# First layer: x requested four batches ahead in its preparation; its attention copies the accumulator ahead of the exponential

**Trace summary.** How to read it: one execution, slowest core, us unless ns; L and a number is a source line. 1 busy time by engine, 2 the same in 40 slices (tenths; PEclk the granted TensorE clock), 3 DMA queues, 4 the chain that set the end, 5 groups by cost and what they waited for, 6 DMA issues and landing times. The chain is left out here.

```text
span 2939.8 us, 62390 instructions
## 1 busy us (share of the span) xinstructions
PE 2625.7 (89%) x15822; PEld 1834.9 (62%) x15822; DVE 1896.2 (65%) x4690; ACT 1432.6 (49%) x2301; POOL 1237.3 (42%) x1821
## 2 busy tenths in 40 slices
PE   6759999999999968999957289999999998899998
PEld 4425455545454537999956156666666665799998
DVE  4578888888888822322237578888888885333344
ACT  1236666666666632222235046666666665344433
POOL 0022212121212124554011268888888886355523
PEclk8759999999999988999965589999999999999999
DMA  4583333333333345665269188888888884777765
GB/s 141 145 254 70 61 70 61 69 63 68 60 71 60 71 179 195 209 214 177 70 175 300 34 186 199 193 197 191 197 190 197 190 198 119 206 229 230 219 182 156
DMA packets 462915, 448.25 MB, mean 152 GB/s; under 512 B 84080, under 2 KB 323184, under 8 KB 461552
## 3 DMA queue, kind: packets, MB, share of 16 engines
q1 hardware_dynamic: 408624, 356.57, 49.1%
q0 software_dynamic: 21296, 55.68, 5.4%
q10 hardware_dynamic: 32912, 35.01, 4.7%
HBM read 212.64 MB, written 106.50 MB: 109 GB/s over the span
## 5 line engine op out<-in xcount | busy, mean ns | idle before, releaser
L1336 DVE TENSOR_REDUCE d_maxima<-d_ps_m 128x1 f32<-128x512 f32 x1024 | 676.4, 688 | 110.7 <-PE d_ps_m L1409 101.0
L1308 ACT ACTIVATE normed<-d_ps_s 128x1024 f32<-128x1024 f32 x512 | 503.8, 1022 | 352.8 <-PE d_ps_s L1390 352.8
L1963 ACT ACTIVATE d_probs<-d_ps_s 128x512 f32<-128x512 f32 (+1 forms) x704 | 365.7, 562 | 238.4 <-PE d_ps_s L2162 236.4
L1409 PE MATMUL d_ps_m<-d_k,d_q 96*128 96x512 f32 x1024 | 398.0, 433 | 16.7 <-DVE d_ps_o L1324 16.3
L826 PEld LDWEIGHTS c_ps_y<-c_down,c_hT 128*128 128x128 f32 x3328 | 403.0, 192 | 9.2
L826 PE MATMUL c_ps_y<-c_down,c_hT 128*128 128x128 f32 x3328 | 406.2, 275 | 0.0
L814 PE MATMUL c_ps_h<-c_xT,c_up 128*128 128x256 f32 x1664 | 401.5, 385 | 0.0
L862 POOL DMA_INDIRECT routed<-c_y,c_tags x288 | 277.6, 964 | 290.2 <-DVE c_y L999 216.0
L2053 DVE CUSTOM_DVE_ANT_0 d_masked<-d_ps_m,mask 128x384 f32<-128x384 f32 (+1 forms) x512 | 298.6, 621 | 114.4 <-PE d_ps_m L2187 113.1
L1409 PEld LDWEIGHTS d_ps_m<-d_k,d_q 96*128 96x128 f32 x1024 | 196.3, 192 | 272.8 <-DVE d_maxima L1336 220.9
L1390 PE MATMUL d_ps_s<-d_q,d_k 98*128 98x512 f32 x1024 | 333.3, 408 | 0.0
(11 more groups left out here) (282 smaller groups left out, 3624.7 us busy)
## 6 DMA issues: line engine op xcount, KB each, us to landing
d_qk<-d_parts SPq DMA_DIRECT2D x768, 128.0 KB
c_down<-in_down SPq DMA_DIRECT2D x152, 256.0 KB
d_x<-d_x_parts ACTq DMA_DIRECT2D x192, 128.0 KB, 2.9
c_up<-in_up SPq DMA_DIRECT2D x76, 258.0 KB
c_up<-in_up SPq DMA_DIRECT2D x76, 256.0 KB
c_rows<-slots_in SPq DMA_DIRECT2D x144, 132.0 KB, 2.6
d_q<-q SPq DMA_DIRECT2D x128, 128.0 KB
slots_in<-pads POOLq DMA_DIRECT2D x18, 528.0 KB, 4.3
```

The costliest lines, as they stand in the source:

```text
L1308: act.activation(probs[:, offset % PROBS, 2 * pair:2 * pair + 2, 0:wide], pair_scores(kb, pair), ACT.Exp, scale=L.scale).then_inc(exps, 1)
L1336: dve.tensor_reduce(maxima[:, h, qb:qb + 1], ps_m[r][:, :], AX.X, ALU.max).then_inc(drained, 1)
L1409: mm = pe.matmul(bank[:, 0:wide], q[g][0:M_ROW, h, qb * P:(qb + 1) * P], k[g][0:M_ROW, h, 0:wide], start=True, stop=True)
L1963: act.activation(probs[kb][:, i * heads:(i + 1) * heads, :], ps_s[r][:, 0:heads * wide].rearrange("p (h n) -> p h n", h=heads), ACT.Exp, s ...
```

**Timings so far.**

| What | Value |
|---|---|
| median of 3 runs | 2936.02 us (2935.59 to 2945.23) |
| the profiled execution's own time | 2941.66 us |
| its span in the profile | 2939.8 us |
| busy: TensorE / VectorE / ScalarE / GpSimd | 89% / 65% / 49% / 42% |
| preparation, 52 to 87 us: granted TensorE clock, DMA share | 0.79, 0.52 |
| preparation, 87 to 122 us: granted TensorE clock, DMA share | 0.68, 0.53 |
| attention, 300 to 1000 us: granted TensorE clock, TensorE busy | 1.00, 671.74 of 700 us |
| copies of the accumulator, first to last | 231.3 to 1062.8 us |

**Task.**

```python
xn = _layernorm(x, axis=-1)                       # x: (16, 512, 128)
q = (xn @ Wq + bq).reshape(Bb, Nn, 16, 8)         # k and v likewise
q = jnp.einsum('bnhe,ei->bnhi', q, Wp)            # k likewise
scores = jnp.einsum('bnhi,bmhi->bnhm', q, k) / math.sqrt(8)
attn = jax.nn.softmax(scores, axis=-1)
out = jnp.einsum('bnhm,bmhe->bnhe', attn, v).reshape(Bb, Nn, E)
```

**Change tried.** Preparation: x has four buffers with a semaphore each, in place of two, and SyncE requests four batches at the start and batch b + 4 where it requested b + 2. Attention: in the step in which ScalarE copies the accumulator, the copy and its waits come ahead of both exponentials rather than between them. Nothing else differs.

```diff
+    AHEAD = 4
...
-        x = sb(f"a{l}_x", [P, 2, TPB, P])
+        x = sb(f"a{l}_x", [P, AHEAD, TPB, P])
...
-        x_in = [S(f"x_in{s}") for s in range(2)]
+        x_in = [S(f"x_in{s}") for s in range(AHEAD)]
...
-                    wait(sp, normed, TPB * (b - 1))
-                    sp.dma_start(x[:, b % 2], x_view[b]).then_inc(x_in[b % 2], 16)
+                    wait(sp, normed, TPB * (b - AHEAD + 1))
+                    sp.dma_start(x[:, b % AHEAD], x_view[b]).then_inc(x_in[b % AHEAD], 16)
...
-                load(0)
-                load(1)
+                for b in range(AHEAD):
+                    load(b)
                 for b in range(BATCH):
-                    if b + 2 < BATCH:
-                        load(b + 2)
+                    if b + AHEAD < BATCH:
+                        load(b + AHEAD)
...
-                    dve.wait_ge(x_in[s], 16 * (b // 2 + 1))
+                    dve.wait_ge(x_in[b % AHEAD], 16 * (b // AHEAD + 1))
...
                     _, _, kb, n, u = at(b, offset)
+                    if kb == LAG and inside(u - 1, UNITS):
+
+                        act.wait_ge(pv, TPB * u)
+                        if inside(u - 2, UNITS):
+                            act.wait_ge(filled, item(b, offset + 1 - TPB, TURN)[0] + 1)
+                        act.activation(o[:, :], ps_o[:, :], ACT.Copy).then_inc(o_copied, 1)
                     for pair in range(2):
...
-                        if pair == 0 and kb == LAG and inside(u - 1, UNITS):
-
-                            act.wait_ge(pv, TPB * u)
-                            if inside(u - 2, UNITS):
-                                act.wait_ge(filled, item(b, offset + 1 - TPB, TURN)[0] + 1)
-                            act.activation(o[:, :], ps_o[:, :], ACT.Copy).then_inc(o_copied, 1)
```

More of the change, by code:

```diff
@@ L397, in measure @@
                     s = b % 2
-                    dve.wait_ge(x_in[s], 16 * (b // 2 + 1))
+                    dve.wait_ge(x_in[b % AHEAD], 16 * (b // AHEAD + 1))
                     wait(dve, sd_done, b - 1)
                     for t in range(TPB):
-                        dve.bn_stats(stats[:, s, t, :], x[:, s, t, :]).then_inc(stat, 1)
+                        dve.bn_stats(stats[:, s, t, :], x[:, b % AHEAD, t, :]).then_inc(stat, 1)
                     dve.wait_ge(stat, TPB * (b + 1))
@@ L412, in norm @@
                     for t in range(TPB):
-                        dve.tensor_scalar(xn[:, b, t, :], x[:, s, t, :], mean_var[:, s, t, 0:1],
+                        dve.tensor_scalar(xn[:, b, t, :], x[:, b % AHEAD, t, :], mean_var[:, s, t, 0:1],
                                           rstd[:, s, t:t + 1], ALU.subtract, ALU.mult).then_inc(normed, 1)
```

**Forecast.** The prediction took two successive stages to lie on the path to the end: preparation, with no engine full, and attention, paced by TensorE's matmuls. Gains of 37 + 33 = 70 us gave 2866 us, range 2848 to 2890 us.

**After the run.** The edit saved 2.3% of the run time.

The kernel takes 2868.7 us (median of 4 executions, 2868.16 to 2876.32), against 2935.81 us before (4 executions). The ratio is 0.9771 with a 95% interval of 0.9745 to 0.9797: 67 us, or 2.3%, faster.

A forecast was written before the change was run, and what follows sets the result against it.

The forecast's parts named there:

- The ring behind the wait for x: Preparation: TensorE, ScalarE and VectorE in turn take over at 5.8 us a batch, so 2.8 us of 8.62 is gained.
- How often it gains: Preparation: 2.8 us gained 14 times, 40 us, less 3 us for the TensorE clock: 37 us.
- The clock: Preparation: with less idling TensorE runs mostly at its higher clock; lower-level batches take some 2 us more, 3 us taken off.
- The copy fits into ScalarE's idle time: Attention: the accumulator copy, 0.59 us, moved forward fits into ScalarE's 1.10 us of idle time before the exponential.
- What it is worth: Attention: of TensorE's 35.5 us waiting for the copy over 63 units, 0.56 us each, nearly all returns: 33 us.
- The sum: Whole kernel: 37 us from the preparation plus 33 us from the attention, 70 us gained.
- The way to a slower kernel that the prediction named: Preparation regains only some 10 us at lower clock; attention's copy delays exponentials, 38 us: 2964 us; chance of slower 0.01.

**Why the prediction was right, and where its sizes were off.**

**The main cause.** The kernel became faster because two waits, one in each of two stages that follow one another, set the pace of nearly every round of their stage, and both went. In the preparation VectorE waited about 3.9 us a batch for x; without that the stage, up to the first row maximum of the attention, ended 33.6 us sooner. In the attention TensorE waited once a unit (a batch and four heads) for a copy that stood behind an exponential on ScalarE; without that the stage became 39.0 us shorter. Each part alone gained its own share, 28.9 us with the earlier request alone and 39.0 us with the copy moved alone, against 67.1 us with both. What made x late was the place of its request on SyncE, behind the stores: with two buffers kept, the request moved ahead of the stores and the copy moved as in the change, no wait for x was left either, and the preparation ended at 161.3 us, where four buffers gave 162.6 us.

**The ring behind the wait for x: right.** The prediction did not count the whole wait of 3.9 us as gained, because a ring through TensorE, ScalarE and VectorE would take over at 5.8 us a batch. The period measured is 5.81 us, and the wait that stands there now is VectorE's 1.29 us for ScalarE's rounding, behind TensorE's projection.

**How often it gains: mis-sized.** The term was 14 times 2.8 us, less 3 us for batches at the lower clock: 37 us. It measured 33.6 us. The number of periods was off: before the change VectorE waited 14 times for x, but the first of these waits, for batch 0, stays (2.98 us, then 3.02 us): its request goes out first in both kernels, at 20.06 us. The twelve periods from the fourth normalization to the last went from 104.23 to 72.22 us together, 32.0 us. The three before them gave only 0.4 us: one lost its wait of 2.83 us and became 1.8 us shorter, another became 1.4 us longer, as the router's matmuls and the projection of k took 1.71 and 2.06 us in it rather than 1.24 and 1.10 us. The way from the last normalization to the first maximum gave 1.2 us.

**The clock: its size right, its reason not shown.** The prediction expected mostly the higher level, because TensorE would idle less. Of the twelve periods nine took 5.80 to 5.81 us and three took 6.56, 6.62 and 6.77 us, 2.5 us more in all, where 3 us had been set aside. One of the three in the changed kernel's timeline:

```profile
68.67 1.59 PE L487 MATMUL a_ps_j<-a_xT,wk 128*128 128x512 f32 x2
...
72.01 0.69 DVE L436 TENSOR_TENSOR values<-a_ps_v,first 128x512 f32<-128x512 f32 x1 [0.24 <-PE a_ps_v L504]
```

The projection took 1.59 us rather than 1.10 us, and VectorE had to wait for the values as well. With x ready early, TensorE's idle stretches became shorter (1.65 us before the transposition, where they had been up to 4.57 us), and the granted clock over 87 to 122 us went from 0.68 to 0.90. But the three slower batches followed idle stretches of 1.64 and 1.65 us, as long as those ahead of batches at the full level, so these rows do not show what lowered the clock in them. In the stretches of the changed kernel around that batch the granted clock (the third column from the end) is 1.00, the level of 2.4 GHz, and then 0.69, an average over both levels:

```profile
55.00:68.00 13.00, 8.95 (x54) 6.35 (x55) 10.27 (x41) 4.31 (x8) 0.00 (x0) 1.00 0.78 228
68.00:73.50 5.50, 5.19 (x21) 3.33 (x19) 3.41 (x13) 1.74 (x4) 0.00 (x0) 0.69 0.70 194
```

In the kernel before it was 0.50, the level of 1.2 GHz, through a whole batch (69.7 to 75.5 us), after a stretch in which TensorE had been idle for 4.46 us.

**The copy fits into ScalarE's idle time: right.** It ends before the scores are there, and the product that needs it starts 1.24 us later. With the copy made twice in a row the kernel took 2865.8 us, no longer than with one, so there is even more room than the prediction needed.

**What it is worth: mis-sized.** The term was 33 us; the stage became 39.0 us shorter. The prediction took the row of TensorE's waits, 35.5 us over 63 units or 0.56 us each, and then a little off it. A unit in fact went from 13.31 to 12.71 us, 0.60 us, 63 times 37.8 us. That is the lateness of the product itself. In the kernel before:

```profile
1004.07 0.63 PE L1409 MATMUL d_ps_m<-d_k,d_q 96*128 96x512 f32 x2
...
1005.22 1.04 PE L1426 MATMUL d_ps_o<-normed,d_v 128*9 128x512 f32 x8 [0.52 <-ACT d_o L1317]
```

The product began 1.15 us after the matmuls ahead of it; now the two begin at 910.02 and 910.58, 0.56 us apart, a difference of 0.59 us. The Trainium skill, page "Perfetto Trace Analysis", section "Tensor Engine Instruction (MATMUL, LD_WEIGHTS)", says that a matmul's end in the profile is estimated rather than observed. These rows agree: an idle time that counts from such an end came to 0.52 us in this step, the starts to 0.59 us.

The 1.2 us from 37.8 to 39.0 us come from the last two units. No scores for later maxima are left there, and before the change TensorE waited over twice as long for the copy:

```profile
1045.16 1.05 PE L1426 MATMUL d_ps_o<-normed,d_v 128*9 128x512 f32 x8 [1.24 <-ACT d_o L1317]
...
1055.45 1.05 PE L1426 MATMUL d_ps_o<-normed,d_v 128*9 128x512 f32 x8 [1.23 <-ACT d_o L1317]
```

From first product to first product these two units went from 13.32 to 12.03 us and from 10.29 to 9.18 us, 2.4 us together rather than twice 0.60.

**The sum.** 37 + 33 = 70 us stood against 67.1 us by the medians. By the stages it was 33.6 + 39.0 = 72.6 us: one term was 3.4 us too large and the other 6.0 us too small, and the medians show 5.5 us less than the stages. That the predicted 2866 us lie within 3 us of the 2868.7 us measured is in part luck. The way to a slower kernel that the prediction named, TensorE staying at the lower clock and the copy delaying the exponentials, did not come about: the clock rose, and after the copy ScalarE still idles for 0.19 us before the scores are there.

**What stays open.** The medians show about 5 us less than the stages. The execution of the kernel before that was traced took 2941.66 us, 5.85 us over the median, while that of the changed kernel, 2868.45 us, lay at its median; and both stages of the kernel before lasted the same to 0.5 us in the traces with one of the two parts alone. So, by these traces, the 5 us lie in the rest of the program. This rest, which the change does not touch, lasted 1877.0 us in the profile of before, 1876.2 us after, 1873.7 us with the request alone and 1868.2 us with the copy alone. Over these four executions it spans 8.8 us, and not in the order of the changes; that the rest gives back part of the gain is not shown, and not excluded either.

**What to carry to other kernels.**

Look at what stands ahead of a request in the issuing engine's program, before adding buffers: a load behind stores that wait for the end of the round is late however free its buffer is. With two buffers and the request ahead of the stores the first row maximum of the attention came at 161.3 us, with four buffers at 162.6 us, against 196.2 us before. And a short evacuation that frees an accumulator belongs ahead of a long instruction that is itself waiting; what it gains is better read from the starts of the instructions it held up than from a row of waits, and what of a wait comes back is set by the next ring.

**What was not expected of the hardware.**

The second layer's attention is the same program in all these kernels, but from its first exponential to its last copy it took 2452.5 - 1677.8 = 774.7 us in the kernel with the copy alone and 2427.8 - 1645.9 = 781.9 us in the changed kernel. The rows of the first, then of the changed kernel:

```profile
L1963 ACT ACTIVATE d_probs<-d_ps_s x704: 471/592/637, 1677.8 to 2450.6; 128x512 f32<-128x512 f32 x112, 128x384 f32<-128x384 f32 x64
...
L2012 ACT ACTIVATE d_o<-d_ps_o x64: 589/591/617, 1695.2 to 2452.5; 128x512 f32<-128x512 f32 x64
```

```profile
L1964 ACT ACTIVATE d_probs<-d_ps_s x704: 472/592/639, 1645.9 to 2425.8; 128x512 f32<-128x512 f32 x112, 128x384 f32<-128x384 f32 x64
...
L2013 ACT ACTIVATE d_o<-d_ps_o x64: 589/592/619, 1666.2 to 2427.8; 128x512 f32<-128x512 f32 x64
```

7.2 us lie between two traces of an untouched stage; why, no row shows. The first attention repeated to within 1 us between traces of the same program: 866.6 and 866.5 us before the copy was moved, 827.6, 827.7 and, with the request ahead of the stores, 826.7 us after. A gain of a few microseconds is safer read from the stage it was made in than from the whole.
